# Moving the transposition of the split maxima into the next turn, and ending the projections earlier

**Trace summary.** How to read it: one execution, slowest core, us unless ns; L and a number is a source line. 1 busy time by engine, 2 the same in 40 slices (tenths; PEclk the granted TensorE clock), 3 DMA queues, 4 the chain that set the end, 5 groups by cost and what they waited for, 6 DMA issues and landing times.

```text
span 2197.7 us, 33316 instructions
## 1 busy us (share of the span) xinstructions
PE 1387.0 (63%) x10342; PEld 690.3 (31%) x10342; DVE 1188.6 (54%) x4186; ACT 756.6 (34%) x1599; POOL 1142.9 (52%) x1190
## 2 busy tenths in 40 slices
PE   3668777877787787778778843677777667700000
PEld 1123333323333232333333321445455445500000
DVE  2656866677676667767767436333333333333333
ACT  0045444444443444444444511222444445400000
POOL 1101255555545545554565566000777777777776
PEclk9978877778777777777877856898888888755555
DMA  4594444454454545445444313899999999922221
GB/s 136 173 288 129 142 134 142 129 151 126 141 152 127 144 126 165 118 136 150 135 138 123 111 64 81 283 294 291 344 333 329 332 328 333 317 60 57 60 59 54
DMA packets 291644, 380.99 MB, mean 173 GB/s; under 512 B 46457, under 2 KB 175627, under 8 KB 291340
## 3 DMA queue, kind: packets, MB, share of 16 engines
q1 hardware_dynamic: 234508, 267.65, 40.8%
q0 software_dynamic: 32768, 67.17, 10.2%
q10 hardware_dynamic: 24192, 44.05, 5.3%
HBM read 218.52 MB, written 160.18 MB: 172 GB/s over the span
## 4 chain that ended last, share of the span: by engine, by line
PE 25%; DVE 19%; POOL 17%; SPq 15%; DMA 11%; issue 10%; ACT 2%; POOLq 0%; DVEq 0%; ACTq 0%
POOL vh L1392 13%; SPq L1286 8%; DVE masked L554 7%; PE bank L693 5%; PE bank L544 4%; DMA km<-k_stacks 3%; DMA prob<-pages 3%; PE bank L424 3%; POOL pages L769 2%; SPq L479 2%; SPq L1293 2%; PE bank L630 2%; DMA k_stacks<-k_part 2%; PE bank L868 2%; SPq L1276 1%
## 5 line engine op out<-in xcount | busy, mean ns | idle before, releaser
L1392 POOL DMA_INDIRECT vh<-results,pos_all x512 | 503.0, 982 | 317.3 <-DMA results<-v_ext 163.6
L554 DVE CUSTOM_DVE_ANT_0 masked<-bank,cb_all 128x512 bf16<-128x512 f32 (+3 forms) x1024 | 444.4, 486 | 290.2 <-PE bank L544 288.3
L769 POOL DMA_INDIRECT pages<-h,pos_s x512 | 503.7, 984 | 163.5 <-issue 163.4
L657 ACT ACTIVATE prob<-bank 128x512 f32<-128x512 f32 x640 | 347.5, 597 | 415.4 <-PE bank L642 410.1
L544 PE MATMUL bank<-km,qm 64*128 64x512 bf16 (+3 forms) x1024 | 209.6, 363 | 165.4 <-DVE rmax L554 105.7
L1402 DVE TENSOR_TENSOR vh<-vh,wts_all 128x1024 f32<-128x1024 f32 x64 | 78.7, 1230 | 401.7 <-DMA vh<-results,pos_all 401.7
L693 PE MATMUL bank<-prob,v_ext 128*32 128x512 f32 (+3 forms) x2048 | 245.0, 562 | 2.0 <-ACT prob L657 2.0
L1310 PE MATMUL bank<-c_all,prob 128*128 128x128 f32 x672 | 133.3, 331 | 156.2 <-DMA prob<-pages 155.8
L630 PE MATMUL bank<-qe,ke 64*128 64x512 bf16 (+3 forms) x1024 | 163.3, 349 | 38.1 <-ACT prob L657 32.5
L544 PEld LDWEIGHTS bank<-km,qm 64*128 64x128 bf16 x1024 | 50.3, 99 | 329.5 <-DVE rmax L554 192.1
L1310 PEld LDWEIGHTS bank<-c_all,prob 128*128 128x128 f32 x672 | 85.5, 164 | 198.8 <-DMA prob<-pages 186.9
(11 more groups left out here) (187 smaller groups left out, 1859.3 us busy)
## 6 DMA issues: line engine op xcount, KB each, us to landing
prob<-wexp SPq DMA_DIRECT2D x672, 96.0 KB
pages<-free_rows SPq DMA_DIRECT2D x42, 1024.0 KB, 7.1
prob<-pages SPq DMA_DIRECT2D x168, 256.0 KB, 4.7
results<-v_ext ACTq DMA_DIRECT2D x168, 256.0 KB
qm<-q_stacks SPq DMA_DIRECT2D x64, 256.0 KB, 3.6
km<-k_stacks SPq DMA_DIRECT2D x64, 256.0 KB, 4.7
qe<-q_stacks SPq DMA_DIRECT2D x64, 256.0 KB, 4.0
ke<-k_stacks SPq DMA_DIRECT2D x64, 256.0 KB, 4.5
```

The source lines that it names most:

```text
L554: last = e.tensor_tensor_reduce(out=masked[:, g % 2, c0:c0 + (i + 1) * P], in0=MX[g % 2][:, c0:c0 + (i + 1) * P], in1=mask_w[:, S - (i + 1 ...
L657: e.activation(prob[:, slot, :], ST[g % 3][:, :], ACT.Exp, scale=SCALE).then_inc(s_exa, 1)
L769: e.indirect_dma_start(out=pages, in_=h2[:, t, :], in_offset=None, out_offset=bass.IndirectOffsetOnAxis(ap=pos_s[:, t * TOPK + k:t * TOPK ...
L1392: e.indirect_dma_start(out=y8[:, i, k, :], out_offset=None, in_=results[0:ready * 4 * GRP * P, :], in_offset=bass.IndirectOffsetOnAxis(ap= ...
```

**Timings so far.**

| what | us |
|---|---|
| median of 3 runs | 2198.05 (2192.43 to 2198.54) |
| profiled execution | 2199.45 |
| its span | 2197.7 |
| PE busy | 1387.0 (63%) |
| DVE busy | 1188.6 (54%) |
| ACT busy | 756.6 (34%) |
| POOL busy | 1142.9 (52%) |

**Computes.**

```python
h = _layernorm(x) * (1 + ca) + sa
q, k, v = split(h @ qkv_w.T + qkv_b)          # (16, 512, 16 heads, 8)
q, k = apply_rope(q), apply_rope(k)
attn = einsum('bqhd,bkhd->bhqk', q, k) / sqrt(8)
attn = softmax(where(mask, -1e9, attn))
x = x + ga * (einsum('bhqk,bkhd->bqhd', attn, v) @ proj_w.T + proj_b)
h = _layernorm(x) * (1 + cb) + sb
top_w, top_idx = top_k(sigmoid(h @ router_w.T + expert_bias), 8)
x = x + gb * (sum over the 8 experts of top_w * expert(h) + shared(h))
```

**Modification.** The transposition, its copy and the store move from the end of the turn that finds the maxima to a stream of their own at 0.015 of the next turn, and from bank MX to the projections' bank MA. The transposition then waits for the last use of MA by the projections, the next projections' first use of MA waits for the copy, and the first two maximum units no longer wait for it. The projections' stream ends at 0.84 of the turn instead of 0.90, and the loads of the first two quarters of `qm` and `km` stand at 0.87 to 0.92 instead of 0.93 to 0.96.

```diff
@@ pre
             def tr(e):
                 pre_d.wait(e, "xn", n)
+                wait(e, s_fina, n - 1)
@@ max_unit
             def begin(e):
                 if u == 0:
                     e.wait_ge(s_ldm[c], 32 * (n + 1))
-                if g < 2:
-                    wait(e, s_fina, n)
-                else:
-                    wait(e, s_mxd, n * 4 * UNITS + g - 1)
+                wait(e, s_mxd, n * 4 * UNITS + g - 1)
@@ max_end
-            mx_b = MX[0][:, :].bitcast(BF16)
+            ma_b = MA[:, :].bitcast(BF16)
             def turn(e):
                 fin_d.wait(e, "m3", n)
+                pre_a.wait(e, "v", min(n + 1, NB - 1))
                 for j in range(3):
-                    last = e.transpose(mx_b[0:64, j * P:(j + 1) * P], rmax_part[:, j, :], identb)
+                    last = e.transpose(ma_b[0:64, j * P:(j + 1) * P], rmax_part[:, j, :], identb)
                 last.then_inc(s_finp, 1)
             def keep(e):
                 e.wait_ge(s_finp, n + 1)
                 wait(e, s_mstore, 32 * n)
-                e.activation(rmax_T[:, :], mx_b[0:64, 0:3 * P], ACT.Identity).then_inc(s_fina, 1)
+                e.activation(rmax_T[:, :], ma_b[0:64, 0:3 * P], ACT.Identity).then_inc(s_fina, 1)
@@ core
-            split, turn, keep, store = max_end(nm) if nm is not None else (None,) * 4
+            split = max_end(nm)[0] if nm is not None else None
...
-            if nm is not None:
-                steps.append({"pe": turn, "act": keep, "sp": store})
@@ gate_step (after the last projections)
                 if q == 0:
-                    pre_a.wait(e, "v", NB - 1)
+                    e.wait_ge(s_fina, NB)
@@ shared
                     if m == 0:
-                        e.wait_ge(s_fina, NB)
+                        e.wait_ge(s_mxd, NB * 4 * UNITS)
@@ turn_a
             if 0 <= i < NB:
+                _, end_turn, end_keep, end_store = max_end(i)
+                streams.append(([{"pe": end_turn, "act": end_keep, "sp": end_store}], 0.015, 0.015))
...
             if i < NB - 2:
-                streams.append((pre(i + 2), 0.02, 0.90, 0.6))
-                streams.append((max_loads(i + 2, (0, 1)), 0.93, 0.96))
+                streams.append((pre(i + 2), 0.02, 0.84, 0.6))
+                streams.append((max_loads(i + 2, (0, 1)), 0.87, 0.92))
```

**After the run.** New time over old: 1.0048, so close to no change.

The changed kernel is slower: median 2208.91 us against 2192.57 us for the kernel before, ratio 1.0048 with a 95% interval of 1.0030 to 1.0067. Its times range from 2182.45 to 2222.41 us, those of before from 2180.61 to 2204.20 us. Of the 40 executions of after 25 took over 2205 us and 12 under 2200 us; the profiled one is of the larger group, and no trace shows the turns of the smaller. The profiled execution of after took 2208.45 us, close to the median; its span is 2206.5 us.

The account below looks back on a forecast made before the run. At each seam the chain of waits through the new keys was taken to bound the kernel; about 20 us over fifteen seams plus 6 us from the value projection inside turns gave 2172 us, range 2142 to 2200.

Parts of the forecast that it names:

- the seam: Between turns: km lands near 831, first maximum product starts near 834.4 instead of 835.7; about 1.3 us each, 20 over fifteen.
- the moved transposition: In the next turn: transposition and copy return as 0.53 and 0.48 us of work in a stretch with room.
- the value projection: Inside the turn: about 2 us of PE at 0.50 clock moves some 4 us forward, where PE has gaps.
- Inside the turn ... I expect a part of it back, some 0.4 us a turn: Value projection leaving the PE-bound half-clock stretch: part of its about 2 us returns, 6 us in all.
- The rival that the prediction gave: Squeezed projections ahead of softmax units on PE and DVE: 2.6 us lost a turn, 2218 us; chance 0.14 slower by over 0.3%.

**Why the prediction was wrong.**

The prediction was 2172 us (2142 to 2200) and faster; the kernel became slower, 2208.91 us in the median against 2192.57.

**The main cause.** TensorE does the same work for longer at half clock: 44.4 us of a 78.5 us turn against 36.2 of 76.3 before, and its busy time rises from 59.5 to 62.6 us a turn. In the changed kernel this hangs, among other things, on the place of one step. The earlier projections put the second query product ahead of the product with the values in TensorE's program order, where it waits for VectorE's rotation. With it there, the clock is at half without a break from 10.4 to 30.9 us into the turn. With this one step put back alone, and everything else of the change kept, the clock is back 23.6 us into the turn read, a turn has 32.9 us at half clock, and the kernel took 2169.2 us; with the complement, the earlier query steps put back and this one left early, it took 2215.6 us with the same 44.4 us at half clock. With the whole query half of the projections put back and only the key half early, a turn took 71.6 us with 27.3 us at half clock, and the kernel 2134.4 us, 2.8% under the kernel before. But the place alone is not enough: with the earlier projections alone (2176.3 us), and with GpSimd's subtraction for the keys held back in the changed kernel (2163.1 us), the product stands in the same early place, and a turn has 34.7 and 32.9 us at half clock.

**Right: the seam.** The prediction said that the key load stops ending the wait, that the count of chosen experts then rules, and that a seam gives about 1.3 us. At the seam it read, the time from the last masked maximum to the next first one fell from 4.53 us (831.82 to 836.35) to 3.28 us (839.28 to 842.56), a gain of 1.25 us, with the first maximum product right behind the count. Over eight turns it fell from 5.74 to 3.24 us, so 2.5 us: the one seam it read was a short one.

**Right: the moved transposition costs little.** Moved alone, with the projections at their old places, the kernel took 2184.7 us against 2195.5 for the kernel before in the same comparison.

**Right in kind: the value projection.** It was to move into a stretch with a better clock; its matmuls fell from 435 to 316 ns in the mean, 32.6 to 21.3 us in all. That is 0.7 us a turn of TensorE's time; what of it reached the turn's length no run shows.

**The step that failed: "Inside the turn ... I expect a part of it back, some 0.4 us a turn".** The prediction added up the seams and this gain, and treated all other projection steps as work that moves without a price; a loss inside the turn stood only in its rival. From the first to the last masked maximum a turn grew from 70.57 to 75.24 us, 4.67 us, against the 2.5 us of the seam. TensorE's idle time fell (16.77 to 15.93 us a turn), while its busy time on the same instructions rose (59.54 to 62.55 us). The rival that the prediction gave, losses of 2.6 us a turn because the squeezed steps stand ahead of other units, has the place right but not what is paid: the time went not into longer idling of TensorE but into the same products at the lower clock. When the wait for the rotation grew from 0.60 to 1.62 us, with the earlier query steps put back, the turn stayed at 78.5 us.

**That the clock carries the time** is seen within one program: with the earlier projections alone (2176.3 us), two neighbouring turns took 77.63 and 72.37 us at granted clocks of 0.74 and 0.81, with 15.94 and 15.65 us of idle TensorE. The two parts of the change do not add up: the moved transposition alone gave 10.8 us, the earlier projections alone 19.1 us, both together cost 16.3. The turns' clock goes with this, though no run shows that it is the reason. With the earlier projections alone the turns vary and only some fall into the long half-clock stretch; with both, ten turns running lie between 78.30 and 78.59 us, each with 44.2 to 44.5 us at half clock.

**New, but not enough to make the kernel slower: VectorE held up by GpSimd.** In twelve turns one normalisation takes 1.88 us instead of 0.34, until GpSimd's subtraction for the keys has ended. The kernel with the whole query half put back (2134.4 us) and the one with the earlier projections alone (2176.3 us) have it too, and both are faster than before. The Trainium skill, "SBUF — State Buffer", section "Who interferes with whom", says that VectorE and GpSimd share one pair of ports as an exclusive lock, that `tensor_scalar` can take it, and that whoever issues first holds it for the whole instruction while the other blocks. The trace agrees in that the normalisation takes 1.88 us against 0.34 and ends 0.1 us after the subtraction; but its record begins at 817.6 us, 0.6 us before that of the subtraction, so who issued first is not shown. Keeping the two apart gave 2163.1 us, but its turns also ran at other clocks (0.73 to 0.83), so what the meeting costs by itself stays open.

**Open.** No run changed the clock and nothing else, so what in this order keeps it low is not settled: from 774.4 to 781.2 us TensorE is busy 6.80 of 6.80 us at 0.50, from 781.2 to 788.1 us 5.46 of 6.90 us, still at 0.50, and the clock returns after a further 6.80 us of 6.80. The Trainium skill, "TensorE: Matmul & The Clock Gate", section "Part 1: The HAM clock gate", says that the lower rate is the default and activity releases it; here the clock does return behind busy stretches, but the busy time of the records did not tell when. Why the early second product leads to the long stretch in every turn only together with the moved transposition, and which part of that move it needs (the place, bank MA or the dropped wait), is also open, and so is why holding back GpSimd's subtraction shortens it.

**What to carry to other kernels.**

Where TensorE is busy four fifths of a turn and at half clock for half of it, the granted clock of the turn belongs into the sum: a gain at a seam of 2.5 us was outweighed in turns with 8 us more at half clock. When a stream is moved forward as a whole, look at each of its steps for what it now stands ahead of in an in-order engine; moving only the steps that feed the wait (here the key half) kept the seam gain and left out the loss. Parts that gain alone may lose together, so each is worth measuring with and without the other.

**What was not expected of the hardware.**

Two neighbouring turns of the same program took 72.37 and 77.63 us at granted clocks of 0.81 and 0.74, with idle times of TensorE that differ by 0.3 us, and in the changed kernel the pattern repeats over four turns to 0.02 us. A wait of about 1 us more on TensorE (0.60 to 1.62 us) did not lengthen the turn, while one step's place was worth 39.7 us of 2209 in the changed kernel. A `tensor_scalar` of 0.34 us took 1.88 us beside a GpSimd subtraction of 1.16 us.
